# Value products of eight heads in one step, two steps a batch of tokens; attention turned two slots later

## The chip, the core and the metric

The program runs on one core of one Trainium2 chip. Time is device time in microseconds of one launch. The engines are TensorE (PE in the profile, its weight loads PEld), VectorE (DVE), ScalarE (ACT), GpSimd (POOL) and SyncE (SP), each with its own queue of instructions that it works off in order; they wait for one another at semaphores. Matmuls write to eight PSUM banks of 128 partitions by 512 floats, which DVE and ACT read.

## What is computed

Two transformer layers over 32 sequences of 256 tokens, 128 wide, in float32. Each adds to its input an attention and a feed-forward part, both taken from the same layer norm. The change lies in the second layer:

```python
xn = _layernorm(x, axis=-1)
x = x + _L1_attn_ref(xn, ...) + _L1_ffn_ref(xn, ...)

def _L1_attn_ref(x, Wqkv_w, Wqkv_b, out_w, out_b, distance_decay):
    B, S, E, H = (2, 256, 128, 16)
    qkv = (x @ Wqkv_w.T + Wqkv_b).reshape(b, s, 3, H, D).transpose(2, 0, 3, 1, 4)
    q, k, v = (qkv[0], qkv[1], qkv[2])
    scores = jnp.einsum('bhsd,bhtd->bhst', q, k) / jnp.sqrt(D)
    scores = scores * jnp.exp(-jnp.abs(distance_decay[0]) * dist)     # dist = |i - j|
    attn = jax.nn.softmax(scores, axis=-1)
    out = jnp.einsum('bhst,bhtd->bhsd', attn, v)
    return out.transpose(0, 2, 1, 3).reshape(b, s, e) @ out_w.T + out_b

def _L1_ffn_ref(x, wg, bg, Wgate, Wup, Wdown):       # 8 experts, the best 2 of each token
    ...
        g = xf @ Wgate[e].T
        u = xf @ Wup[e].T
        h = g * jax.nn.sigmoid(g) * u
        out = out + h @ Wdown[e].T * weights[:, e:e + 1]
```

So there are 16 heads of width 8 on each sequence of 256 tokens, and each token goes through two of eight experts, 128 to 512 to 128 wide.

## The kernel before

The first layer, the second layer's norm and the routing fill the span up to 593.9 us. What follows, to the end at 1720.4 us, is one stage in which attention and experts of the second layer run interleaved. It is the stage that the change is in.

**Batches and slots.** A batch is one sequence: 256 tokens, two tiles of 128. There are 32. In the first 7 (called FIRST) only attention is worked on, while GpSimd spreads the tokens' rows to expert order in DRAM. In the next 23 (MOE) six expert tiles of 128 rows each are worked on beside the attention of a batch. In the last 2 the experts' results are added to x instead. A batch has 16 slots, one a head. The bodies are laid out by `batches()` (L1286 to L1311): batch 0, a loop of 3 turns over two FIRST batches, the first MOE batch, a loop of 11 turns over two MOE batches (L1306), then the last two. Every engine has its own copy of this program, so every engine branches back once in two batches.

**A slot on TensorE** (L1513 to L1541). Slot s takes the scores of head s (L1519, two matmuls into one of two score banks); then turns head s-2 by four 128x128 transposes (L1481); then does what the table `SLOT_OPS` has for the slot; then what `TILE_OPS` has: `gu`, gate and up of an expert tile (L1459, eight 128x128 matmuls in float32, in slots 0, 3, 5, 8, 10, 12), or `yx`, its way down and the transpose of a later tile's rows (L1466, L1472, in slots 4, 6, 9, 11, 13, 15). In float32 each matmul of the program stands as two records in the trace; scores are in bfloat16 and have one.

**The bank `misc`.** All entries of `SLOT_OPS` go through one PSUM bank. TensorE fills it (semaphore `misc_full`), ACT or DVE empties it (`misc_free`), and TensorE waits for that before the next entry. The entries are: `pvN`, the product of the exponentials with v for a group N of four heads (L1489); ACT copies it to `ot` (L1563); `oTN`, its transpose back (L1504), from which DVE divides by the sum (L1695 reciprocal, L1697 product, both in `normalise`) into `at`; `aT`, the transpose of all of `at` (L1506), copied by ACT; `pr`, the product with the output weight (L1508), added to x by DVE (L1704); `nT`, `qk`, `v`, the same for the next batches' q, k and v (L1435, L1438, L1442). `BEFORE` lists the entries that belong to the batch before: a batch's last group of heads, its `aT` and its `pr` are worked off in the next batch. A batch has 13 entries.

**A slot on DVE** (`body`, in the code shown below): first what empties `misc` for the entries of the slot before; then `yx_copy` for a `yx` of the slot before (L1713, L1714), for which a later `gu` waits; then the mask and the row maximum of head s (L1757, two halves); then, if the slot before had a `gu`, its two products (L1677, L1679); then extra work in slots 1, 4, 13 and 15, in slot 15 `rest_a` (L1684). In a MOE batch GpSimd subtracts the row maximum of both halves (L1814), and then, for a `yx` of two slots before, sends the tile's rows to DRAM (L1829). ACT takes the exponential of a turned head (L1583) and the tanh of a `gu` (L1578), and copies bank `misc`. In FIRST batches ACT and DVE share the subtraction (L1589).

So head s travels: scores on TensorE in slot s, maximum on DVE, subtraction on GpSimd, transposes on TensorE in slot s+2, exponential on ACT. `pt` holds the exponentials of the last eight heads, in eight buffers.

## Time and profile before

| | us |
|---|---|
| time before, median of 3 runs | 1724.79 (1723.2 to 1730.83) |
| the profiled run | 1722.21 |
| its span | 1720.4 |
| of it, up to the first slot of batch 0 | 593.9 |
| 7 FIRST batches, 593.9 to 767.7 | 173.8 |
| 23 MOE batches, 767.7 to 1648.0 | 880.3 |
| an MOE batch, mean of the 10 in which DVE branches back, and of the other 13 | 38.66, 37.95 |
| last 2 batches and the end | 72.4 |
| busy: PE, DVE, POOL, ACT | 1402.4, 1258.9, 879.5, 730.4 |

The batches' starts are those of the first score matmul (L1519) of slot 0. The profiled run is 2.6 us under the median. A busy share is a mean over stages that have different limits, so the view to start from is one of single batches.

### The profile page before, as it was taken

Reading aid. Unit: us, or ns where it says so; the run is one execution under the profiler, and the core shown is the slowest. Engines: PE = TensorE matmul, PEld = TensorE weight load, DVE = VectorE, ACT = ScalarE, POOL = GpSimd, SP = SyncE. Lnnn points to the kernel's source line nnn. Section 1 sums busy time; section 2 is a strip of 40 time slices with the busy share of each in tenths; the row PEclk is TensorE's granted clock in tenths of the full one; section 3 lists DMA queues with packets and bytes.
Section 4 is the critical chain, followed back from the end, with each engine's and each line's share of the span. In section 5 each row is a group of like instructions: output and inputs, shape, how many; then the busy total and the mean of one; then the engine's idle time right before and its main releaser. Section 6 shows DMA issues by size and latency. Waiting matters only on the chain.

```text
span 1720.4 us, 41466 instructions
## 1 busy us (share of the span) xinstructions
PE 1402.4 (82%) x10969; PEld 1129.6 (66%) x10970; DVE 1258.9 (73%) x4102; ACT 730.4 (42%) x1472; POOL 879.5 (51%) x1235
## 2 busy tenths in 40 slices
PE   8882666665664388889999999999999999999976
PEld 5671444443463255568888888888888888888854
DVE  5747999999847477777667777776776677767757
ACT  2212333333232288884444444444444444444445
POOL 0002666666610677635555555555555555555545
PEclk9777788878755599999999999999999999999988
DMA  6000000000030355465566655556666555555666
GB/s 216 1 1 0 1 0 0 0 0 0 1 83 0 79 98 99 96 119 142 130 133 140 141 131 128 134 137 130 132 132 147 125 137 128 136 137 127 138 160 215
DMA packets 145909, 165.85 MB, mean 96 GB/s; under 512 B 16304, under 2 KB 95984, under 8 KB 145680
## 3 DMA queue, kind: packets, MB, share of 16 engines
q1 hardware_dynamic: 137040, 146.72, 37.5%
q0 software_dynamic: 8768, 18.11, 3.8%
q14 instruction: 78, 0.64, 0.2%
q8 instruction: 23, 0.38, 0.1%
HBM read 128.83 MB, written 35.94 MB: 96 GB/s over the span
## 4 chain that ended last, share of the span: by engine, by line
PE 45%; DVE 9%; issue 6%; ACT 3%; DMA 2%; DVEq 1%; SPq 1%; POOL 0%; ACTq 0%; POOLq 0%
PE bank L1459 15%; PE bank L1481 8%; PE bank L1489 6%; PE bank L1466 5%; PE bank L1519 5%; DVE sc L1757 3%; PE bank L1438 2%; DVE hh L1677 2%; ACT sc L1589 1%; ACT pt L1583 1%; PE bank L1504 1%; PE bank L1442 1%; PE bank L1508 1%; DMA wdm<-moe_slot_rows 1%; DMA kst<-qk_parts 1%
## 5 line engine op out<-in xcount | busy, mean ns | idle before, releaser
L1814 POOL TENSOR_SCALAR sc<-sc,rmx 128x256 f32<-128x256 f32 x768 | 384.9, 512 | 409.3 <-DVE rmx L1757 407.0
L1757 DVE CUSTOM_DVE_ANT_0 sc<-bank,decay 128x256 f32<-128x256 f32 x1024 | 386.5, 419 | 263.5 <-PE bank L1519 261.2
L1583 ACT ACTIVATE pt<-bank 128x512 f32<-128x512 f32 x512 | 305.0, 596 | 251.0 <-PE bank L1481 240.7
L1481 PE MATMUL bank<-ident,sc 128*128 128x128 f32 x2048 | 317.0, 276 | 7.3 <-POOL sc L1814 5.2
L1459 PE MATMUL bank<-yx,wst 128*128 128x128 f32 x2208 | 276.1, 278 | 5.6 <-DVE yx L1714 5.6
L1459 PEld LDWEIGHTS bank<-yx,wst 128*128 128x128 f32 x2208 | 258.9, 192 | 24.0 <-DVE yx L1713 10.2
L1481 PEld LDWEIGHTS bank<-ident,sc 128*128 128x128 f32 x2048 | 242.7, 142 | 25.7 <-ACT pt L1583 7.6
L1519 PE MATMUL bank<-kst,qst 96*128 96x256 bf16 x1024 | 200.7, 278 | 26.4 <-DMA kst<-qk_parts 15.7
L867 PE MATMUL bank<-wgu,f_xqT 128*128 128x352 f32 x256 | 114.8, 607 | 85.9 <-DVE f_hq L686 84.9
L1578 ACT ACTIVATE hh<-bank 128x512 f32<-128x512 f32 x138 | 82.5, 598 | 235.3 <-PE bank L1459 235.3
L1466 PE MATMUL bank<-wdm,hh 128*128 x1104 | 150.5, 279 | 9.0 <-issue 9.0
L1829 POOL DMA_INDIRECT moe_slot_rows<-yx,xr x138 | 140.0, 1015 | 29.0 <-issue 25.8
L1466 PEld LDWEIGHTS bank<-wdm,hh 128*128 128x128 f32 x1104 | 133.9, 191 | 24.1 <-issue 24.1
L1489 PE MATMUL bank<-pt,va 128*32 128x256 f32 x2048 | 139.1, 389 | 9.0 <-ACT nT L1563 3.8
L1833 POOL DMA_INDIRECT moe_x_rows<-y,slot x128 | 124.4, 972 | 42.4 <-issue 42.1
L867 PEld LDWEIGHTS bank<-wgu,f_xqT 128*128 128x128 f32 x256 | 61.4, 252 | 123.0 <-issue 109.7
L1519 PEld LDWEIGHTS bank<-kst,qst 96*128 96x128 bf16 x1024 | 93.4, 100 | 72.7 <-DVE rmx L1757 25.2
L1589 ACT ACTIVATE sc<-sc,rmx 128x256 f32<-128x256 f32 x200 | 94.9, 503 | 43.7 <-DVE rmx L1757 43.1
L814 ACT ACTIVATE f_sg<-bank 128x704 f32<-128x704 f32 x32 | 24.3, 758 | 192.9 <-PE bank L867 192.9
L1679 DVE SCALAR_TENSOR_TENSOR hh<-hh,bank 128x512 f32<-128x512 f32 x138 | 94.8, 687 | 4.8
L639 POOL TENSOR_TENSOR f_x<-f_x 128x512 f32<-128x512 f32 x16 | 27.2, 1702 | 132.6 <-DVE f_x L634 132.6
L1677 DVE SCALAR_TENSOR_TENSOR hh<-hh,bank 128x512 f32<-128x512 f32 x138 | 94.2, 683 | 0.0
(272 smaller groups left out, 2185.8 us busy)
## 6 DMA issues: line engine op xcount, KB each, us to landing
wst<-in_w_gate_t_dram SPq DMA_DIRECT2D x141, 256.0 KB, 2.9
wst<-in_w_up_t_dram SPq DMA_DIRECT2D x141, 256.0 KB, 3.6
qk_parts<-qkp SPq DMA_DIRECT2D x32, 384.0 KB
qst<-qk_parts SPq DMA_DIRECT2D x192, 64.0 KB
kst<-qk_parts SPq DMA_DIRECT2D x192, 64.0 KB
xr<-moe_x_rows SPq DMA_DIRECT2D x144, 65.0 KB, 3.2
xT<-in_h_t_dram SPq DMA_DIRECT2D x8, 512.0 KB, 8.7
y<-moe_slot_rows SPq DMA_DIRECT2D x8, 512.0 KB, 16.9
```

The source lines that it names most:

```text
L867: mm = pe.matmul(bank[2 * g + k][:, 0:FI], xqT[j][:, k * P:(k + 1) * P], wgu[:, g * FI:(g + 1) * FI], start=True, stop=True)
L1459: mm = pe.matmul(b[:, c * P:(c + 1) * P], wst[i % NW][:, o:o + P], yx[(i - 2) % NY][:, D:2 * D], start=True, stop=True)
L1466: mm = pe.matmul(G_BANK[:, 0:D], hh[i % 2][:, c * P:(c + 1) * P], wdm[:, bass.ds(col + c * D, D)], start=(c == 0), stop=(c == HC - 1))
L1481: mm = pe.transpose(T_BANK[u % 2][:, c * S + i * P:c * S + (i + 1) * P], sc[u % 4][:, i * S + c * P:i * S + (c + 1) * P], ident[:, :])
L1489: mm = pe.matmul(misc[i * VW:(i + 1) * VW, 0:S], va[j][:, (c * H1 + g * HG + i) * VW:(c * H1 + g * HG + i + 1) * VW], pt[(g % 2) * HG + i] ...
L1519: mm = pe.matmul(S_BANK[s % 2][:, i * S:(i + 1) * S], qst[j][:, s * S + i * P:s * S + (i + 1) * P], kst[j][:, s * S:(s + 1) * S], start=Tr ...
L1583: act.activation(pt[u % (2 * HG)][:, :], T_BANK[u % 2][:, :], ACT.Exp, scale=-1.0).then_inc(exped, 1)
L1677: dve.scalar_tensor_tensor(hh[i % 2][:, :], hh[i % 2][:, :], 1.0, g_bank(i, j)[:, :], ALU.add, ALU.mult).then_inc(h_half, 1)
L1757: ins = dve.tensor_tensor_reduce(sc[s % 4][:, i * S:(i + 1) * S], S_BANK[s % 2][:, i * S:(i + 1) * S], decay[:, i * S:(i + 1) * S], 1.0, - ...
L1814: pool.tensor_scalar(sc[s % 4][:, i * S:(i + 1) * S], sc[s % 4][:, i * S:(i + 1) * S], -1.0, rmx[:, q:q + 1], ALU.mult, ALU.add).then_inc( ...
L1829: pool.indirect_dma_start(slot_rows[:, :], bass.IndirectOffsetOnAxis(ap=xr[j][i][:, D:D + 1].bitcast(U32), axis=0), yx[i % NY][:, 0:D], No ...
L1833: pool.indirect_dma_start(x_rows[:, :], bass.IndirectOffsetOnAxis(ap=slot[:, t:t + 1], axis=0), y[:, t * RW:(t + 1) * RW], None).then_inc( ...
```

## The change

The heads are taken in two groups of eight in place of four groups of four. A value step `pv0` or `pv1` now fills the whole bank `misc`: for each half of the heads' group, the same 8 matmuls as before go to one half of the bank. ACT copies 128x512 in one instruction, in place of 128x256 twice; `oT` has four transposes; `normalise` has one reciprocal of 128x16 and two products. The number of matmuls and transposes in a batch stays. The entries of a batch are 9 in place of 13:

| slot | 2 | 3 | 4 | 5 | 6 | 7 | 8 | 9 | 10 | 11 | 12 | 14 | 15 |
|---|---|---|---|---|---|---|---|---|---|---|---|---|---|
| before | pv3 | v | oT3 | aT | pv0 | pr | oT0 | nT | pv1 | oT1 | qk | pv2 | oT2 |
| after | pv1 | v | oT1 | | aT | | pr | nT | pv0 | | qk | oT0 | |

So the first eight heads are multiplied in slot 10 and turned in slot 14, the last eight in slots 2 and 4 of the next batch, and the attention (`aT`) is turned in slot 6. `pt` has ten buffers, given out by the list `PT`. To make room, `rows_left` shrinks: three of the eight pieces of the last sums are loaded into the expert weights' buffers `wst`, for which SP waits for the last weights first (in the last batches alone).

```diff
@@ -1175,10 +1175,9 @@
-        SLOT_OPS = {2: ["pv3"], 3: ["v"], 4: ["oT3"], 5: ["aT"], 6: ["pv0"], 7: ["pr"], 8: ["oT0"], 9: ["nT"],
-                    10: ["pv1"], 11: ["oT1"], 12: ["qk"], 14: ["pv2"], 15: ["oT2"]}
+        SLOT_OPS = {2: ["pv1"], 3: ["v"], 4: ["oT1"], 6: ["aT"], 8: ["pr"], 9: ["nT"], 10: ["pv0"], 12: ["qk"], 14: ["oT0"]}
         OPENING = ("nT", "qk", "v", "nT", "qk")
-        BEFORE = ("pv3", "oT3", "aT", "pr")
+        BEFORE = ("pv1", "oT1", "aT", "pr")
...
         sc = [sbm(f"sc{j}", [P, BANK]) for j in range(4)]
-        pt = [sbm(f"pt{j}", [P, BANK]) for j in range(2 * HG)]
+        HP = 2 * HG
+        pt = [sbm(f"pt{j}", [P, BANK]) for j in range(HP + 2)]
+        PT = [0, 1, *range(4, HP + 2), 2, 3, *range(4, HP + 2)]
-        ot = sbm("ot", [P, S])
-        rz = sbm("rz", [P, QT * HG])
+        ot = sbm("ot", [P, 2 * S])
+        rz = sbm("rz", [P, QT * HP])
...
-        rows_left = sbm("rows_left", [P, NT // 2 * D])
+        rows_left = sbm("rows_left", [P, 2 * HID])
...
-        rows1 = [wdm[:, c * CW:(c + 1) * CW] if c < 4 else rows_left[:, (c - 4) * CW:(c - 3) * CW] for c in range(8)]
+        rows1 = [wdm[:, c * CW:(c + 1) * CW] if c < 4 else [*wst, rows_left][c - 4][:, :] for c in range(8)]
...
                         sp.wait_ge(n_copied, NB)
+                        for i in range(NW):
+                            sp.wait_ge(w_in[i], (MB * TPB // NW + 1) * 32)
                         for k in range(2):
...
                 def values(m, g, j):
-                    pe.wait_ge(exped, m * UNITS + (g + 1) * HG + EARLY)
-                    for c in range(2):
-                        for i in range(HG):
-                            mm = pe.matmul(misc[i * VW:(i + 1) * VW, 0:S],
-                                           va[j][:, (c * H1 + g * HG + i) * VW:(c * H1 + g * HG + i + 1) * VW],
-                                           pt[(g % 2) * HG + i][:, c * S:(c + 1) * S],
-                                           start=(c == 0), stop=(c == 1))
+                    pe.wait_ge(exped, m * UNITS + (g + 1) * HP + EARLY)
+                    for a in range(2):
+                        for c in range(2):
+                            for i in range(HG):
+                                u = g * HP + a * HG + i
+                                mm = pe.matmul(misc[i * VW:(i + 1) * VW, a * S:(a + 1) * S],
+                                               va[j][:, (c * H1 + u) * VW:(c * H1 + u + 1) * VW],
+                                               pt[PT[u]][:, c * S:(c + 1) * S], start=(c == 0), stop=(c == 1))
...
+                    if op[:2] == "oT":
+                        for k in range(2 * QT):
+                            mm = pe.transpose(misc[:, k * P:(k + 1) * P], ot[:, k * P:(k + 1) * P], ident[:, :])
+                        mm.then_inc(misc_full, 1)
+                        return
                     for k in range(QT):
-                        if op[:2] == "oT":
-                            mm = pe.transpose(misc[:, k * P:(k + 1) * P], ot[:, k * P:(k + 1) * P], ident[:, :])
-                        elif op == "aT":
+                        if op == "aT":
...
                     dst = {"nT": nT, "aT": atT, "pv": ot}[op[:2]]
                     act.wait_ge(misc_full, m + 1)
-                    act.activation(dst[:, :], misc[:, 0:S], ACT.Copy).then_inc(misc_free, 1)
+                    act.activation(dst[:, :], misc[:, 0:2 * S if op[:2] == "pv" else S], ACT.Copy).then_inc(misc_free, 1)
...
                 def exp(n, s):
                     u = (s - LAG) % UNITS
                     act.wait_ge(turned, n * UNITS + s - LAG + 1 + EARLY)
-                    act.activation(pt[u % (2 * HG)][:, :], T_BANK[u % 2][:, :], ACT.Exp, scale=-1.0).then_inc(exped, 1)
+                    act.activation(pt[PT[u]][:, :], T_BANK[u % 2][:, :], ACT.Exp, scale=-1.0).then_inc(exped, 1)
...
-                for op in ("pv3", "aT"):
+                for op in ("pv1", "aT"):
...
                 def normalise(m, i, u):
 
-                    o = misc[:, 0:QT * P].rearrange("p (k h w) -> p k h w", k=QT, w=VW)
-                    z = rz[:, :].rearrange("p (k h) -> p k h", k=QT)
+                    o = misc[:, :].rearrange("p (a k h w) -> p a k h w", a=2, k=QT, w=VW)
+                    z = rz[:, :].rearrange("p (a k h) -> p a k h", a=2, k=QT)
                     dve.wait_ge(misc_full, u + 1)
-                    dve.reciprocal(z, o[:, :, :, HD1]).then_inc(rz_done, 1)
-                    dve.wait_ge(rz_done, m * (H1 // HG) + i + 1)
-                    dve.tensor_tensor(at[:, :].rearrange("p (k h w) -> p k h w", k=QT, w=HD1)[:, :, i * HG:(i + 1) * HG, :],
-                                      o[:, :, :, 0:HD1], z.unsqueeze(3).broadcast_to((P, QT, HG, HD1)),
-                                      ALU.mult).then_inc(misc_free, 1)
+                    dve.reciprocal(rz[:, :], misc[:, :].rearrange("p (x w) -> p x w", w=VW)[:, :, HD1]).then_inc(rz_done, 1)
+                    dve.wait_ge(rz_done, m * 2 + i + 1)
+                    for k in range(QT):
+                        v = at[:, k * D + i * HP * HD1:k * D + (i + 1) * HP * HD1].rearrange("p (a h w) -> p a h w", a=2, w=HD1)
+                        ins = dve.tensor_tensor(v, o[:, :, k, :, 0:HD1], z[:, :, k, :].unsqueeze(3).broadcast_to((P, 2, HG, HD1)),
+                                                ALU.mult)
+                    ins.then_inc(misc_free, 1)
...
                 batches(dve, body, first_tiles, last_tile)
-                for op in SLOT_OPS[UNITS - 1]:
-                    out_op(NB - 1, op)
```

The order below is that in which instructions stand on an engine; the line numbers after the change are a few higher (L1757 becomes L1767, L1713 becomes L1723, L1703 and L1707 are the reciprocal and the product).

TensorE, slots 5 and 6 of a MOE batch, before (`at` is the attention, `wst` an expert's weights, `pt` the exponentials):

```order
L1519 MATMUL bank<-kst,qst 128x256 x2
L1481 MATMUL bank<-ident,sc 128x128 x4
L1506 MATMUL bank<-ident,at 128x128 x2
L1459 MATMUL bank<-yx,wst 128x128 x8
L1519 MATMUL bank<-kst,qst 128x256 x2
L1481 MATMUL bank<-ident,sc 128x128 x4
L1489 MATMUL bank<-pt,va 32x256 x8
```

and after:

```order
L1527 MATMUL bank<-kst,qst 128x256 x2
L1485 MATMUL bank<-ident,sc 128x128 x4
L1463 MATMUL bank<-yx,wst 128x128 x8
L1527 MATMUL bank<-kst,qst 128x256 x2
L1485 MATMUL bank<-ident,sc 128x128 x4
L1514 MATMUL bank<-ident,at 128x128 x2
```

The transpose of the attention has moved from ahead of the gate and up products to behind them, and the value step of slot 6 is gone.

DVE, the end of the MOE loop, slots 14 and 15 of its second batch, before:

```order
L1752 REGISTER_ALU
L1757 ISA sc,rmx<-bank,decay 128x256
L1757 ISA rmx 128x1
L1757 ISA sc,rmx<-bank,decay 128x256
L1757 ISA rmx 128x1
L1683 REGISTER_ALU
L1684 TENSOR_TENSOR qk<-qk,qkp 128x512
L1306 REGISTER_ALU
L1306 COMPARE_AND_BRANCH
```

and after:

```order
L1703 RECIPROCAL rz<-bank 128x16
L1704 ISA
L1707 TENSOR_TENSOR at<-bank,rz 128x64 x2
L1762 REGISTER_ALU
L1767 ISA sc,rmx<-bank,decay 128x256
L1767 ISA rmx 128x1
L1767 ISA sc,rmx<-bank,decay 128x256
L1767 ISA rmx 128x1
L1691 REGISTER_ALU
L1692 TENSOR_TENSOR qk<-qk,qkp 128x512
L1308 REGISTER_ALU
L1308 COMPARE_AND_BRANCH
```

The division of a group of heads now stands between the maxima of slots 14 and 15, ahead of the branch.

DVE, the head of the MOE loop, slot 0, before:

```order
L1306 ISA
L1695 RECIPROCAL rz<-bank 128x8
L1696 ISA
L1697 TENSOR_TENSOR at<-bank,rz 128x2x32
L1709 ISA
L1712 ISA
L1713 COPY yx<-bank 128x128
L1714 TENSOR_SCALAR yx<-bank,xr_5 128x128
```

and after:

```order
L1308 ISA
L1722 ISA
L1723 COPY yx<-bank 128x128
L1724 TENSOR_SCALAR yx<-bank,xr_5 128x128
```

No division is left at the head of a batch. In all, the body of DVE's MOE loop, two batches, has 340 instructions before and 328 after, that of its FIRST loop 300 and 288.

## Rows read from the trace of the kernel before

**Rows 1.** Windows, a FIRST and an MOE batch: us, busy us by engine, clock, DMA.
```profile
693.00:718.00 25.00, 20.55 (x186) 14.36 (x184) 19.64 (x90) 21.65 (x50) 16.42 (x17) 1.00 0.49 95
1303.50:1341.40 37.90, 36.19 (x336) 31.52 (x334) 26.57 (x102) 16.30 (x30) 21.40 (x39) 1.00 0.59 136
```

**Rows 2.** PE timeline, slots 5 to 8: start, us, line, [idle before <-released by].
```profile
1008.55 2.02 PE L1459 MATMUL bank<-yx,wst 128*128 128x128 f32 x16 [0.26 <-DVE yx L1714]
1010.41 0.38 PE L1519 MATMUL bank<-kst,qst 96*128 96x256 bf16 x2
1011.17 1.07 PE L1489 MATMUL bank<-pt,va 128*32 128x256 f32 x16
1012.17 1.16 PE L1466 MATMUL bank<-wdm,hh 128*128 x8
...
1015.10 0.44 PE L1504 MATMUL bank<-ident,ot 128*128 128x128 f32 x2
1015.38 2.05 PE L1459 MATMUL bank<-yx,wst 128*128 128x128 f32 x16
1017.27 0.38 PE L1519 MATMUL bank<-kst,qst 96*128 96x256 bf16 x2
```

**Rows 3.** PE timeline, slots 11 and 12 of the same batch.
```profile
1023.66 1.06 PE L1466 MATMUL bank<-wdm,hh 128*128 x8
...
1025.92 1.13 PE L1438 MATMUL bank<-nT,wqkv 128*128 128x256 f32 x4 [0.43 <-DVE at L1697]
1026.89 1.95 PE L1459 MATMUL bank<-yx,wst 128*128 128x128 f32 x16
```

**Rows 4.** Waits of DVE over all MOE batches: us in total, times, longest.
```profile
DVE rz L1695 <- issue: 20.9, 10, 2.2
```

**Rows 5.** DVE timeline where one turn of the MOE loop ends.
```profile
1033.47 0.74 DVE L1684 TENSOR_TENSOR qk<-qk,qkp 128x512 f32<-128x512 f32 x1
1036.30 0.21 DVE L1695 RECIPROCAL rz<-bank 128x8 f32<-128x8 f32 x1 [2.09 <-issue]
```

**Rows 6.** Waits of PE over all FIRST batches: us in total, times, longest.
```profile
PE bank L1504 <- ACT ot L1563: 11.7, 7, 2.0
```

**Rows 7.** DVE timeline, slot 12, of the batch in rows 3.
```profile
1025.41 0.20 DVE L1695 RECIPROCAL rz<-bank 128x8 f32<-128x8 f32 x1
1025.65 0.22 DVE L1697 TENSOR_TENSOR at<-bank,rz 128x64 f32<-128x64 f32 x1
1026.06 0.34 DVE L1714 TENSOR_SCALAR yx<-bank,xr 128x128 f32<-128x128 f32 x1
```

**Rows 8.** ACT timeline, slots 2 and 3 of an MOE batch without the branch.
```profile
999.97 1.26 ACT L1583 ACTIVATE pt<-bank 128x512 f32<-128x512 f32 x2
1001.75 0.38 ACT L1563 ACTIVATE ot<-bank 128x256 f32<-128x256 f32 x1 [0.53 <-PE bank L1489]
```

**Rows 9.** POOL timeline, slot 14 to slot 0 ahead of it.
```profile
994.75 2.27 POOL L1814 TENSOR_SCALAR sc<-sc,rmx 128x256 f32<-128x256 f32 x4 [0.66 <-DVE rmx L1757]
997.18 1.02 POOL L1829 DMA_INDIRECT moe_slot_rows<-yx,xr  x1 [0.15 <-issue]
998.24 0.93 POOL L1814 TENSOR_SCALAR sc<-sc,rmx 128x256 f32<-128x256 f32 x2
```

**Rows 10.** PE timeline, slots 2 and 3 there.
```profile
999.99 0.60 PE L1481 MATMUL bank<-ident,sc 128*128 128x128 f32 x4
1000.62 1.07 PE L1489 MATMUL bank<-pt,va 128*32 128x256 f32 x16
```

**Rows 11.** DMA queues, 1033.08 to 1109.6, one turn from its branch: packets, MB, share.
```profile
q14 instruction: 5, 0.04, 0.2%
```

**Rows 12.** DMA queues, 1032.5 to 1033.08, up to that branch.
```profile
q14 instruction: 1, 0.01, 3.3%
```

**Rows 13.** DMA queues, 670 to 766, FIRST batches: all that are listed.
```profile
q1 hardware_dynamic: 7926, 5.81, 40.5%
q0 software_dynamic: 1888, 3.93, 16.0%
```

More of the change, by code:

```diff
@@ L1223, in build @@
         sc = [sbm(f"sc{j}", [P, BANK]) for j in range(4)]
-        pt = [sbm(f"pt{j}", [P, BANK]) for j in range(2 * HG)]
+        HP = 2 * HG
+        pt = [sbm(f"pt{j}", [P, BANK]) for j in range(HP + 2)]
+        PT = [0, 1, *range(4, HP + 2), 2, 3, *range(4, HP + 2)]
+        assert len(PT) == H1 == 2 * HP
         rmx = sbm("rmx", [P, 4 * QT])
-        ot = sbm("ot", [P, S])
-        rz = sbm("rz", [P, QT * HG])
+        ot = sbm("ot", [P, 2 * S])
+        rz = sbm("rz", [P, QT * HP])
         at = sbm("at", [P, QT * D])
```

## The prediction, made before the changed kernel was run

> **What bounds the kernel now.** I read, in this order, the windows of single batches, PE's timeline through one MOE batch, the waits of DVE and PE by stage, then DVE and POOL at the places where PE waits, and last the queues that fetch instructions. [rows 1] shows two regimes. An MOE batch takes 37.9 us, and PE is busy for all but 1.7 us of it; DVE has 26.6, POOL 21.4, ACT 16.3. So in these 23 batches what PE does, and the few places where it waits, sets the time. A FIRST batch takes 25.0 us with PE at 20.6 and ACT at 21.7: there the hand-overs between engines set it.
>
> In the MOE batch the reader is to see four kinds of loss in PE's rows. One is the value step itself, 1.00 us from its start to the next [rows 2]. The second is what stands around it: the `yx` behind it is busy 1.16 where another has 1.06 [rows 3], so .1 goes at the change from its 32-column matmuls to full ones, and I take as much ahead of it. The third are entries of bank `misc` that wait for DVE's division: `qk` waits .43 in slot 12. The fourth is DVE itself: `gu` of slot 5 starts when DVE's `yx` copy is done [rows 2], whatever stands ahead of it on PE.
>
> Ten of the batches hold DVE's branch. There DVE stops, released by nothing that the profile shows [rows 4], 2.1 us long between `rest_a` and the division [rows 5]. Those batches average 38.66 us against 37.95. So the stop costs .71 a batch, ten times.
>
> In FIRST batches PE waits in slot 15 for ACT's copy of the value product, 11.7 us in seven batches [rows 6], as that copy stands behind a split of q and k on ACT.
>
> **The change in an MOE batch without the branch**, slot by slot.
> Slots 6 to 8 take 6.86 us (1010.41 to 1017.27) [rows 2]. The value step goes (1.00) with the .1 on either side, `oT0` goes (.28), and the `gu` behind it is busy 1.95 again [rows 3] and not 2.05 (.1). `aT` comes in, two transposes, .2. Sum -1.4.
> Slot 10 has 16 matmuls a group where it had 8. The first eight cost 1.00, of which some .1 is the change that isn't paid twice: +.9.
> Slots 11 and 12: `oT1` is gone, and `qk` no longer waits for a division. Next is DVE: its `yx` copy stood behind the division, reciprocal .24 and product .2 [rows 7]. Without it the copy's second half, now from 1026.06 on, ends at 1025.96. `qk` started .05 after its division had ended; a `gu` has weights to load as well, and I take .25, so it starts at 1026.2 in place of 1026.89: -.65 (at .05 it would be -.9).
> Slots 4 and 5: `aT` leaves, but `gu` waits for DVE still [rows 2], and DVE's chain has a second product in it, .20 by [rows 7]: +.2.
> Slots 2 and 3: `v` waits for ACT's copy of the product. It is 128x512 now, and an exponential of that shape takes .60, where the copy takes .38 [rows 8]: +.2.
> Slots 13 to 2: PE loses the value step and `oT2` and has `oT0` with four transposes, so it comes to slot 2 about .9 us earlier. But DVE now divides between the maxima of slots 14 and 15: reciprocal .24 and two products of .20, +.62 by [rows 7]. All that hangs on the maximum of slot 15 comes later by that: POOL's subtraction, its send of a tile (1.02), its subtraction for slot 0 [rows 9]. That one ended at 999.17 and PE took the head at 999.99 [rows 10], so .8 us were free. They are used up: the subtraction ends at 999.8, and the last two transposes and the value step follow at 1000.15 in place of 1000.62. Then the step is .9 longer. Net +.4 at slot 3.
> Sum -1.4 + .9 - .65 + .2 + .2 + .4 = -.35. That is **-.35 a batch**, bounded by -1.0 (if nothing of POOL's chain is late) and +.3 (if PE also waits for it in slot 1). ACT's 128x512 copies, four transposes in slot 4 and one more wait of SP in the last batches lie under DVE's or PE's other work; if that cover is gone they cost up to .2 each.
>
> **The branch.** DVE's MOE loop has 340 instructions, its FIRST loop 300. In one turn of the MOE loop five fetches of instructions run, .04 MB together, that is 8 KB each [rows 11]; while the FIRST loop turns there are none at all [rows 13]. PE, ACT and POOL show no such stop where they branch. So a loop of 300 turns within what the engine holds, and one of 340 does not. Through the body the fetches come about once in 128 instructions, the last of them just ahead of the branch [rows 12], and two more follow behind the branch. I read it so: the engine holds a few such blocks, a fetch is called for one block ahead, and the old body's last one brings a block from beyond the loop, which throws out the loop's head. The new MOE body has 328, and the loop starts 15 instructions earlier in DVE's program, so that its end lies before the point that called for that block. So I expect that the loop stays resident and the stop goes, with a chance of some .7; rows show only 300 and 340, and 328 is nearer to the one that stops. If it goes, a batch with the branch becomes one without: -.71 -.35 = -1.05, ten times. If it stays, it comes behind the division and not before it; DVE's first maximum of slot 0 is then .2 later than now, no PE gain from slots 13 to 2 is kept, and the batch is +.3.
>
> The Trainium skill ("Runtime: NRT & Kernel Launch", "Instruction fetch mechanics") says that most engines hold 512 instructions in two pages of 256, and that a taken branch out of the two pages forces a fetch before execution goes on. The stop at the branch agrees with its second half. By the first, a body of 340 could lie in two pages already, and 12 instructions fewer would change nothing by themselves; the fetches here are of 8 KB, not 16 [rows 11]. That rule would give the case in which the stop stays, (B) below.
>
> MOE sum: 13 x -.35 - 10 x 1.05 = **-15**; with the stop, -4.6 + 3 = -2.
>
> **FIRST.** The wait of 1.67 a batch [rows 6] goes with `oT2`; with it two of four value steps' changes (.2 each) and .3 of ACT's copies. Against it stand ACT's 21.7 us of 25 [rows 1] and the division ahead of slot 15's maximum, .62, on the way to a subtraction. Bounds 0 and -2.1 a batch; nothing in the rows favours an end, and I take -1.05, **-7.3** in seven batches.
>
> **The last two batches.** They gain at the removed value steps as an MOE batch does, but the end is a plain chain: value step, copy, transposes, division, which grows by .9 + .2 + .2 + .2 = 1.5. Ahead of it some 2.3 go. **-.8**, between -3 and +2. The loads into the weights' buffers wait for weights that landed batches ago.
>
> Sum -15 - 7.3 - .8 = -23. The profiled run of 1722.2 would be 1699, and the median, 2.6 above it, **1701**.
>
> **Rivals.**
> (B) The stop stays. MOE -2, FIRST -7.3, last -.8: -10, **1714.7**. For it: 328 is near 340, and which blocks are held is read off two loops. Against it: the missing fetches of the FIRST loop.
> (C) Slower: the hand-over around the batch's end. The division of eight heads stands ahead of slot 15's maximum, and POOL's subtraction there is held up by `rest_a` (four halves take 2.27 [rows 9], where a pair takes .93: .4 lost). If the division pushes both the send of the tile and the subtraction of slot 0 behind `rest_a`, and `gu` of slot 0 can't cover it since PE arrives .9 earlier, then PE waits in slots 1 and 2 and the batch is +.75 and not -.35. It decides from +.37 a batch, where it eats the rest. With the stop kept, 23 x .75 - 8 = +9: **1734**. Against it: .8 us were free there, and only .6 is asked for.
> (D) The change does its part, but FIRST gives nothing, as ACT is full and takes the wait over: 1708. It is within the forecast's own range.
>
> **Chances.** Forecast .65 (of which D .1), B .25, C .10. About .5%, 8.6 us, is what a measurement of this kernel can tell from no change, so the bound is 1716.2. The forecast's case is all faster; B lies on the bound, more below than above; C is slower. Faster .75, same .16, slower .09. The range reaches from 1692 (the forecast with FIRST at -2.1 and MOE at -.4 a batch) to 1717 (B with its own spread).
>
> **What the profile after would show.** Step by step: slots 6 to 8 at about 5.45 us; `gu` of slot 12 some .65 earlier; a new wait of PE in slot 2 for POOL (L1481's successor), about 1 us or more in each MOE batch, in place of the waits for the division in slots 5 and 12; value steps of 1.9 us; MOE batches of 37.6, and the same width with the branch as without. No stop on DVE at the branch, and no row for instruction fetches within a turn. If 10 batches stay .7 to 2 us wider, B holds. In FIRST batches the wait for ACT's copy in slot 15 is gone, and they take about 23.9. What would make me wrong: a stop of DVE that moved rather than went; PE waits in slots 1 and 2 above 2 us; FIRST batches still at 25.

## The result: nine thousandths faster, and the profile after

| | before | changed | changed, a second time |
|---|---|---|---|
| median of the runs, us | 1724.03 | 1708.54 (1706.66 to 1712.89) | 1711.66 (1707.2 to 1715.99) |
| ratio to before, 95% interval | | .991 [.9883, .9937] | .9924 [.9894, .9954] |
| the profiled run, its span | 1722.21, 1720.4 | 1712.89, 1711.1 | 1714.19, 1712.5 |
| the stage begins at | 593.9 | 603.1 | 603.1 |
| 7 FIRST batches | 173.8 | 173.2 | 173.2 |
| 23 MOE batches | 880.3 | 862.3 | 861.9 |
| an MOE batch with DVE's branch, without | 38.66, 37.95 | 37.47, 37.47 | 37.46, 37.46 |
| last two batches and the end | 72.4 | 72.5 | 74.3 |

The changed kernel is 15.5 us faster by the medians; 23 were forecast. In the untouched first layer TensorE is granted half its clock for 64.9 us from about 53.5 us on in the changed kernel's two profiled runs, and for 44.4 us from about 66 us on in those of every other kernel here, where the stage begins 7 to 9 us earlier, and the single runs of several kernels, the one before too (1719 to 1725, and 1730 to 1732), lie in two groups about as far apart. So I compare from the stage's start on: 1126.5 us before, 1108.0 and 1109.4 after.

A width "with DVE's branch" is the mean of the ten batches behind a branch; a width "without" is the middle one of the other 13, here and in the table of experiments, as it was ahead of the prediction (37.95, where the mean is 37.97). The first MOE batch is wider than the others of its kernel in most kernels, here 38.06.

The windows of the changed kernel, two FIRST and two MOE batches; the second MOE batch starts with DVE's branch (us, then busy us of PE, PEld, DVE, ACT and POOL, granted clock, DMA share, GB/s):

```profile
649.40:673.68 24.28, 20.65 (x184) 14.06 (x185) 18.45 (x87) 20.99 (x47) 15.46 (x25) 1.00 0.48 89
673.68:699.97 26.29, 22.54 (x185) 14.43 (x185) 18.73 (x87) 21.10 (x47) 19.93 (x21) 0.94 0.47 96
1001.70:1039.20 37.50, 35.91 (x337) 31.58 (x336) 26.36 (x103) 16.00 (x28) 22.00 (x39) 1.00 0.62 136
1039.20:1076.60 37.40, 35.82 (x336) 31.51 (x334) 26.28 (x102) 16.00 (x28) 21.91 (x39) 1.00 0.60 137
```

The MOE batches answer to [rows 1] and are alike from the second on: branch or not makes no difference. The FIRST batches are not alike: one with the clock at 1.00 takes 24.28, its neighbour at .94 takes 26.29.

DVE's timeline over the end of a turn of the MOE loop, where [rows 5] had the stop:

```profile
1040.13 0.69 DVE L1692 TENSOR_TENSOR qk<-qk,qkp 128x512 f32<-128x512 f32 x1
1040.74 0.28 DVE L1723 COPY yx<-bank 128x128 f32<-128x128 f32 x1
```

The stop is gone: .61 from start to start, the length of the first. The DMA queues from 1001 to 1076, over one turn, all that are listed:

```profile
q1 hardware_dynamic: 8750, 9.47, 56.8%
q0 software_dynamic: 384, 0.79, 3.8%
```

No instruction fetch is left, where [rows 11] had five.

PE's timeline in slots 5 to 8, which answers to [rows 2]:

```profile
978.34 2.02 PE L1463 MATMUL bank<-yx,wst 128*128 128x128 f32 x16 [1.25 <-DVE yx L1724]
980.20 0.38 PE L1527 MATMUL bank<-kst,qst 96*128 96x256 bf16 x2
980.42 0.60 PE L1485 MATMUL bank<-ident,sc 128*128 128x128 f32 x4
980.86 0.38 PE L1514 MATMUL bank<-ident,at 128*128 128x128 f32 x2
...
985.63 0.39 PE L1527 MATMUL bank<-kst,qst 96*128 96x256 bf16 x2
```

Slots 6 to 8 take 5.43 us where they took 6.86. And `gu` of slot 5 now waits 1.25 us for DVE, in each of 23 batches.

PE's timeline in slots 2 and 3, which answers to [rows 10]:

```profile
1005.27 0.39 PE L1527 MATMUL bank<-kst,qst 96*128 96x256 bf16 x2
1005.93 0.79 PE L1485 MATMUL bank<-ident,sc 128*128 128x128 f32 x4 [0.28 <-POOL sc L1822]
1006.65 1.93 PE L1495 MATMUL bank<-pt,va 128*32 128x256 f32 x32
1008.52 0.39 PE L1527 MATMUL bank<-kst,qst 96*128 96x256 bf16 x2
```

In slot 2 the turned head waits for POOL's subtraction, which it did not before: it starts .66 us behind the scores and not .22. The value step takes 1.87 (1006.65 to 1008.52).

### The profile page after: what moved, and what is told of

Same layout as the page of the kernel before. It is cut to its first block, busy times and chain, and to the rows that moved or that the text cites. A ratio compares the mean times of both kernels' runs of the same rounds, so it can differ in the third digit from the quotient of the medians.

```text
span 1711.1 us, 40996 instructions
## 1 busy us (share of the span) xinstructions
PE 1403.1 (82%) x10969; PEld 1137.6 (66%) x10970; DVE 1237.0 (72%) x4038; ACT 720.6 (42%) x1408; POOL 888.9 (52%) x1235
## 4 chain that ended last, share of the span: by engine, by line
PE 41%; DVE 12%; issue 7%; ACT 2%; DMA 2%; DVEq 1%; POOL 1%; SPq 1%; POOLq 0%; ACTq 0%
PE bank L1463 13%; PE bank L1485 8%; PE bank L1495 7%; DVE sc L1767 5%; PE bank L1470 5%; PE bank L1527 4%; PE bank L1446 1%; PE bank L1442 1%; DVE yx L1724 1%; ACT pt L1591 1%; DVE hh L1685 1%; DVE at L1707 1%; POOL sc L1822 1%; ACT sc L1597 1%; DVE rmx L1767 1%
## 5 line engine op out<-in xcount | busy, mean ns | idle before, releaser
L1767 DVE CUSTOM_DVE_ANT_0 sc<-bank,decay 128x256 f32<-128x256 f32 x1024 | 388.4, 420 | 304.0 <-PE bank L1527 302.7
L1485 PE MATMUL bank<-ident,sc 128*128 128x128 f32 x2048 | 329.5, 280 | 20.9 <-POOL sc L1822 16.5
L1485 PEld LDWEIGHTS bank<-ident,sc 128*128 128x128 f32 x2048 | 237.9, 142 | 62.9 <-issue 20.4
L1837 POOL DMA_INDIRECT moe_slot_rows<-yx,xr x138 | 149.3, 1082 | 28.1 <-issue 24.6
L1470 PE MATMUL bank<-wdm,hh 128*128 x1104 | 145.8, 275 | 0.0
L1495 PE MATMUL bank<-pt,va 128*32 128x256 f32 x2048 | 130.7, 398 | 7.7 <-ACT nT L1571 5.0
L1495 PEld LDWEIGHTS bank<-pt,va 128*32 128x32 f32 x2048 | 62.5, 114 | 57.1 <-issue 16.4
L1687 DVE SCALAR_TENSOR_TENSOR hh<-hh,bank 128x512 f32<-128x512 f32 x138 | 94.8, 687 | 4.8
L639 POOL TENSOR_TENSOR f_x<-f_x 128x512 f32<-128x512 f32 x16 | 27.2, 1701 | 132.5 <-DVE f_x L634 132.5
```

The source lines that it names most:

```text
L1470: mm = pe.matmul(G_BANK[:, 0:D], hh[i % 2][:, c * P:(c + 1) * P], wdm[:, bass.ds(col + c * D, D)], start=(c == 0), stop=(c == HC - 1))
L1485: mm = pe.transpose(T_BANK[u % 2][:, c * S + i * P:c * S + (i + 1) * P], sc[u % 4][:, i * S + c * P:i * S + (c + 1) * P], ident[:, :])
L1495: mm = pe.matmul(misc[i * VW:(i + 1) * VW, a * S:(a + 1) * S], va[j][:, (c * H1 + u) * VW:(c * H1 + u + 1) * VW], pt[PT[u]][:, c * S:(c + ...
L1767: ins = dve.tensor_tensor_reduce(sc[s % 4][:, i * S:(i + 1) * S], S_BANK[s % 2][:, i * S:(i + 1) * S], decay[:, i * S:(i + 1) * S], 1.0, - ...
L1837: pool.indirect_dma_start(slot_rows[:, :], bass.IndirectOffsetOnAxis(ap=xr[j][i][:, D:D + 1].bitcast(U32), axis=0), yx[i % NY][:, 0:D], No ...
```

## The experiments

Nine kernels, each timed in three rounds against the kernel before the change, and the changed kernel once more. The widths of batches are those of each kernel's one profiled run. In all nine the stage begins at 594 to 596 us, in the changed kernel's profiles at 603.1, so it is the stages, and not the medians, that are to be set against the changed kernel's.

| kernel | median us | ratio [95%] | FIRST | MOE | with branch / without | last and end |
|---|---|---|---|---|---|---|
| shifted 16 | 1743.21 | 1.0123 [1.0083, 1.0164] | 174.7 | 897.3 | 40.97 / 37.47 | 73.5 |
| shifted 16, PE filled | 1727.29 | 1.0027 [1.0005, 1.0049] | 171.3 | 884.3 | 39.33 / 37.47 | 74.9 |
| before, shifted 80 | 1718.63 | .9981 [.9957, 1.0006] | 173.2 | 875.7 | 38.23 / 37.96 | 72.2 |
| FIRST filled | 1707.98 | .9917 [.9884, .9951] | 167.5 | 864.5 | 37.47 / 37.47 | 75.4 |
| attention turned in slot 5 | 1702.80 | .9869 [.9832, .9906] | 172.0 | 859.4 | 37.35 / 37.35 | 73.7 |
| division at the head | 1693.61 | .9833 [.9786, .9881] | 172.1 | 853.9 | 37.03 / 37.03 | 71.9 |
| and yx copied first | 1680.19 | .9737 [.9703, .977] | 172.7 | 840.8 | 36.46 / 36.46 | 70.9 |
| and nin later | 1676.98 | .9715 [.9677, .9753] | 171.1 | 835.8 | 36.26 / 36.26 | 73.1 |
| and FIRST filled | 1681.20 | .9738 [.968, .9796] | 172.0 | 835.8 | 36.28 / 36.28 | 73.3 |

### Is it the place of the loop, or its size?

DVE's first MOE batch stands ahead of the loop in its program. One instruction more in each of its 16 slots moves the loop by 16 and leaves it as it is:

```diff
                     for s in range(UNITS):
+                        if isinstance(n, int) and n == FREE:
+                            for _ in range(1):
+                                dve.sem_inc(dve_passed, 1)
```

> The changed kernel with 16 semaphore increments more on DVE in the first MOE batch, one a slot, which is ahead of the MOE loop. The loop's body keeps its 328 instructions and starts 16 later in DVE's program. Theory (place): the stop at DVE's branch hangs on where the body lies against the points at which the engine calls for a block of 128 instructions; 16 later a third such point falls into the body again, so the 2 to 3 us stop is back at the 10 turns, five 8 KB instruction fetches a turn, and the MOE batches with the branch are .7 to 1.1 us wider: the run is 7 to 11 us slower than the changed kernel. Rival (size): 328 fits where 340 didn't, the place doesn't matter: no stop, all MOE batches 37.47, within 1 us of the changed kernel.

The stop is back. Waits of DVE over the MOE batches, then DVE's timeline at one branch, then PE's behind it:

```profile
DVE yx L1723 <- issue: 23.6, 10, 2.4
```

```profile
883.73 0.69 DVE L1692 TENSOR_TENSOR qk<-qk,qkp 128x512 f32<-128x512 f32 x1
886.73 0.29 DVE L1723 COPY yx<-bank 128x128 f32<-128x128 f32 x1 [2.31 <-issue]
```

```profile
885.54 0.60 PE L1485 MATMUL bank<-ident,sc 128*128 128x128 f32 x4
888.02 0.39 PE L1527 MATMUL bank<-kst,qst 96*128 96x256 bf16 x2 [1.87 <-DVE rmx L1770]
888.45 1.06 PE L1485 MATMUL bank<-ident,sc 128*128 128x128 f32 x4
889.43 3.18 PE L1495 MATMUL bank<-pt,va 128*32 128x256 f32 x32
892.55 0.39 PE L1527 MATMUL bank<-kst,qst 96*128 96x256 bf16 x2
```

The queue of instruction fetches in one turn, 884.2 to 962.8:

```profile
q14 instruction: 5, 0.04, 0.3%
```

Five fetches again, with the same 328 instructions in the body. So the place decides. But the price is far above what I expected: 3.5 us a turn and not .7 to 1.1, and the run is slower than the kernel before. PE waits 1.87 us for DVE's maximum, which it did not have to before, and the value step behind it takes 3.12 us (889.43 to 892.55) and not 1.87.

The converse, on the kernel before, with five instructions a slot:

```diff
                     for s in range(UNITS):
+                        if isinstance(n, int) and n == FREE:
+                            for _ in range(5):
+                                dve.sem_inc(dve_passed, 1)
```

> The kernel before with 80 semaphore increments on DVE in the first MOE batch, five a slot, ahead of the MOE loop, whose body stays at 340 instructions and starts 80 later. Theory (place): only two of the points at which a block is called for are left in the body, so the stop at the branch goes although the body is as long as before: ten MOE batches fall from 38.66 to 37.95, 7 us less; the increments lie in DVE's idle time of one batch and cost under 2 us. Rival (size): 340 is too long, the stop stays and the run is the same as before or 1 us slower.

DVE's timeline where a turn ends:

```profile
1034.28 0.73 DVE L1684 TENSOR_TENSOR qk<-qk,qkp 128x512 f32<-128x512 f32 x1
1034.94 0.19 DVE L1695 RECIPROCAL rz<-bank 128x8 f32<-128x8 f32 x1
```

The stop is gone with the body at 340, as the place has it. It gives 38.66 - 38.23 = .43 a batch, 4.6 us in the MOE stage with what is left, not 7; in the time it is 3.4 us, which the interval [.9957, 1.0006] doesn't part from nothing. A batch behind the branch stays .2 to .3 wider by itself. So of the 18.0 us that the change gains in the MOE batches 4.6 are the stop, and 875.7 - 862.3 = 13.4 are the value steps, waits and division moved. The split holds in this order alone: with the stop kept, the same change makes the MOE batches 897.3 - 880.3 = 17.0 us longer, and the stop is then worth 35.0.

### What does a stop cost after the change?

The shifted kernel once more, with work for PE while it waits. `misc` is free there, and `pv1` writes over it. The condition `j == 0` takes in the loop's first batch too, which has no branch ahead of it:

```diff
+                        if tiles and s == 2 and j == 0:
+                            pe.wait_ge(misc_free, use(n, "pv1"))
+                            for _ in range(16):
+                                pe.transpose(misc[:, 0:P], ident[:, :], ident[:, :])
                         pe.wait_ge(scored_max, n * UNITS + s - 1 + EARLY)
```

> The shifted kernel, in which DVE's stop at the branch is back, with 16 transposes of the identity more on PE in slot 2 of each MOE batch behind the branch, ahead of the scores that wait for DVE (1.87 us there); nothing reads them and they take 1.8 us. Theory: of the 3.5 us that the stop costs a turn, some 1.9 are the wait and 1.6 the half clock that PE is granted for 3.4 us behind it; with PE busy through the wait the clock stays at 1.0, and the ten batches with the branch fall from 41.0 to about 39.4, the run by some 15 us. Rival: all 3.5 us are hand-overs between DVE, POOL and PE; the added work changes nothing or makes the ten batches up to 1.8 us wider.

PE's timeline at the same branch:

```profile
886.00 1.91 PE L1528 MATMUL bank<-ident 128*128 128x128 f32 x16
888.21 0.39 PE L1531 MATMUL bank<-kst,qst 96*128 96x256 bf16 x2 [0.30 <-DVE rmx L1774]
888.64 0.81 PE L1485 MATMUL bank<-ident,sc 128*128 128x128 f32 x4
889.38 1.93 PE L1495 MATMUL bank<-pt,va 128*32 128x256 f32 x32
```

And the windows behind the stop, first without the filling work, then with it:

```profile
885.30:888.60 3.30, 1.39 (x12) 0.88 (x10) 1.87 (x11) 1.19 (x2) 1.78 (x3) 1.00 0.41 111
888.60:892.00 3.40, 3.40 (x29) 1.50 (x32) 2.62 (x9) 0.60 (x1) 2.96 (x6) 0.50 0.34 127
```

```profile
885.30:888.60 3.30, 3.00 (x26) 2.46 (x25) 1.68 (x9) 1.19 (x2) 1.59 (x3) 1.00 0.39 133
888.60:892.00 3.40, 3.36 (x43) 1.93 (x42) 2.96 (x10) 1.19 (x2) 2.96 (x6) 1.00 0.24 87
```

The value step starts at the same time, 889.38 against 889.43, though PE has done 1.8 us of useless work, and takes about 1.9 us again. With 1.39 us of work in the 3.3 us of the wait TensorE is granted 1.2 GHz for the next 3.4 us (clock .50), with 3.00 it keeps 2.4 GHz (1.00). The batch falls from 40.97 to 39.33. So of the 3.5 us a turn 1.64 are the clock, and the 1.86 that are left come with the wait. Adding work made the shifted kernel 16 us faster. Where PE doesn't wait it costs time: the loop's first batch, with no stop ahead, takes 38.77 with the transposes and 37.43 without.

A wait of this length doesn't always bring the clock down. This is a stretch of the kernel before, in slot 15 of a FIRST batch, where PE waits 1.61 us for ACT ([rows 6]):

```profile
714.90:718.00 3.10, 1.35 (x12) 0.78 (x8) 2.88 (x13) 2.57 (x7) 0.00 (x0) 1.00 0.08 26
```

PE is busy for 1.35 of 3.1 us, hardly more than the 1.39 of 3.3 ahead of the stretch at half clock, and the clock stays at 1.00 through the whole next batch. The ten stretches at half clock are turns of one loop in one profiled run, all at the same place of the turn, and not ten trials. What parts the two cases is open.

### Did the clock eat the gain of the FIRST batches?

In the changed kernel's trace the clock falls to one half in slot 1 or 2 of five FIRST batches, for 3.4 us each (6.8 in one). The first of the five, at 627.2, the kernel before has too, at 618.5; the other four it doesn't have. Ahead of one of them PE is busy for 4.1 of 6.3 us, in short pieces, where the kernel before had a value step; behind it follows the value step of slot 2:

```profile
672.00:678.30 6.30, 4.12 (x24) 2.08 (x24) 5.82 (x27) 5.37 (x13) 4.86 (x5) 1.00 0.13 42
678.38:681.90 3.52, 3.52 (x33) 1.40 (x33) 0.88 (x5) 1.63 (x4) 2.90 (x3) 0.52 0.48 169
```

The test fills PE there:

```diff
                         mm.then_inc(scores, 1)
+                        if kind == FIRST and s in (15, 0, 1, 2):
+                            for _ in range(4):
+                                pe.transpose(G_BANKS[0][:, 0:P], ident[:, :], ident[:, :])
                         if s >= LAG or not first:
                             turn(n, s)
```

> The changed kernel with four transposes of the identity more on PE, between the scores and the turned head, in slots 15, 0, 1 and 2 of FIRST batches, into a bank that FIRST doesn't use; nothing reads them. They are 16 times .11 us, 1.8 us of PE a batch, put where PE waits 3 to 4 us. Theory (clock): the FIRST batches gave back what the value steps saved because PE, idle between slots 14 and 2, is granted half its clock in the long value step of slot 2 (4 of 7 batches, 3.4 to 6.8 us each). With PE kept busy there the clock stays at 1.0 and the four batches of 24.9 to 26.3 fall to some 24.3 to 24.8: FIRST 3 to 5 us shorter than the changed kernel's 173.2. Rival (work): the widths come from ACT and DVE, or the added PE work pushes the turned heads back: FIRST the same or up to 5 us longer.

Windows of two FIRST batches:

```profile
643.00:667.20 24.20, 21.80 (x202) 16.04 (x200) 18.29 (x87) 20.98 (x46) 17.57 (x28) 1.00 0.53 95
667.20:691.30 24.10, 21.66 (x201) 16.03 (x200) 18.30 (x87) 20.98 (x46) 18.31 (x20) 1.00 0.54 103
```

FIRST takes 167.5 us, 5.7 less, and behind its first slots no stretch is at half clock. So in this kernel the clock did eat it. The time of the run hardly shows it (.9917 against .991 and .9924): the first MOE batch (40.07 for 38.06) and the end came out 2 to 3 us longer in this profile, each with a stretch at half clock of its own, 3.4 us at 765.3 and 20.5 us from 1649.4 on. With the first MOE batch counted in, 3.7 of the 5.7 us are left. In the last kernel of this study the same filling gave nothing: FIRST 172.0 against 171.1, one dip left where there were two, right at the passage to the MOE batches. So one test of two bears the filling out, each by a single profile.

The changed kernel as it is, again:

> The changed kernel once more, unchanged. In the profiled run the stage began at 603.1 us, where the kernel before and all others began at 594 to 596, and in four FIRST batches PE was at half clock. Theory: the late start is that one execution, in which the clock fell at 53.7 us and not at 65.5, so the stage begins at 594 to 597 here; the half clock in FIRST batches comes with the change, so at least two such dips are there again and FIRST stays at 171 to 175 us. Rival: the late start belongs to the changed kernel, and it is at 600 or more again; or FIRST falls to 168 to 170 without dips.

Four dips in FIRST again (654.1, 701.9, 729.2 and 753.1) besides the one that the kernel before has too (626.8), and FIRST at 173.2: they come with the change. The stage began at 603.1 again, where I had expected 594 to 597, so that half of the rival came true in both profiles. The six times of this kernel run from 1707.2 to 1716.0, and only the profiled ones show where the stage begins. Whether the change makes the early fall of the clock more frequent is open.

### The division ahead of slot 15's maximum

```diff
-        SLOT_OPS = {..., 12: ["qk"], 14: ["oT0"]}
+        SLOT_OPS = {..., 12: ["qk"], 15: ["oT0"]}
...
                 batches(dve, body, first_tiles, last_tile)
+                for op in SLOT_OPS[UNITS - 1]:
+                    out_op(NB - 1, op)
```

> The changed kernel with oT0 in slot 15 instead of 14, so that DVE divides the first eight heads at the head of the next batch, behind slot 15's maximum and rest_a, where the division of four heads stood before. Theory (hand-over): in the changed kernel the .65 us division ahead of slot 15's maximum delays POOL's subtraction, the send of a tile and the subtraction for slot 0, for which PE waits in slots 0 to 2; without it slots 13 to 2 fall from 11.22 by .3 to .6 us, 7 to 12 us in 23 batches. Rival: the division then stands ahead of slot 0's yx copy and maximum and delays these by as much, and the batch stays within .15 us of 37.47, or is wider.

37.03 a batch, .44 less, 8.4 us in the MOE batches; the rest of the way from 1708.5 to 1693.6 us is mostly the stage's start, 594.0 for 603.1. PE in slot 2:

```profile
994.18 0.38 PE L1527 MATMUL bank<-kst,qst 96*128 96x256 bf16 x2
994.40 0.80 PE L1485 MATMUL bank<-ident,sc 128*128 128x128 f32 x4
995.13 1.93 PE L1495 MATMUL bank<-pt,va 128*32 128x256 f32 x32
```

Slot 2 took 3.23 us and takes 2.80. The wait ahead of its turned head, .66 from score to turn in the changed kernel, is .22 now. So the division ahead of slot 15's maximum is what cost the changed kernel .44 a batch.

### Turning the attention later

```diff
-        SLOT_OPS = {..., 4: ["oT1"], 6: ["aT"], 8: ["pr"], ...}
+        SLOT_OPS = {..., 4: ["oT1"], 5: ["aT"], 8: ["pr"], ...}
```

> The changed kernel with the attention turned in slot 5, ahead of the gate and up products, as before the change, and pr left in slot 8. Theory: gu of slot 5 waits 1.2 us for DVE's yx copy in every MOE batch, and the division that aT waits for ends .5 us before that copy, so aT fits into the wait; .2 us of PE go from slot 6: MOE batches at 37.25 to 37.5, 0 to 5 us less, so turning later brought nothing of the gain. Rival: aT needs the division, starts just behind it, and pushes gu back by .1 to .3 (slot 5 longer, slot 6 shorter): 37.4 to 37.8, 0 to 8 us more, so turning later was worth that.

PE in slot 5:

```profile
967.22 0.44 PE L1514 MATMUL bank<-ident,at 128*128 128x128 f32 x2 [0.59 <-DVE at L1707]
967.87 2.02 PE L1463 MATMUL bank<-yx,wst 128*128 128x128 f32 x16 [0.22 <-DVE yx L1724]
```

The transpose fits into the wait: slot 5 stays at 3.93, slot 6 loses .22, of which slot 8 gives .1 back. 37.35 against 37.47 a batch. Turned later, the attention costs .12 a batch, so that part of the change gives nothing; `pr`, which the change moved from slot 7 to 8, was left where it is and wasn't tested by itself.

### What PE still waits for

The 1.25 us in slot 5 are DVE's queue: nin copy, division, yx copy. Two edits on top of the division at the head, one after the other: in slot 5 DVE copies yx before it divides; nin is copied in slot 7.

```diff
                     for s in range(UNITS):
+                        if tiles and s == 5:
+                            yx_copy(n, TILE_OPS[4][0][1], j)
                         for op in SLOT_OPS.get((s - 1) % UNITS, []):
...
-                        if tiles and (s or not (isinstance(n, int) and n == FREE)):
+                        if tiles and s != 5 and (s or not (isinstance(n, int) and n == FREE)):
```

> The kernel with the division at the head of the batch, and in slot 5 DVE copies yx before it divides, not after. Theory: PE's 1.2 us wait for that copy in slot 5 is DVE's queue, in which the .65 us division stands ahead; with the copy first gu starts .6 us earlier, aT of slot 6 has time: MOE batches 37.03 to some 36.4, 14 us less. Rival: the gain comes back as a wait for aT in slot 6 or for POOL and DVE in slots 6 to 8, and batches stay above 36.8.

```diff
-                        if s == 4 and not unused(n, "nT"):
+                        if s == 7 and not unused(n, "nT"):
                             norm_next(n + 2)
```

> The same with the copy of the next input (nin) moved from slot 4 to slot 7 on DVE. Theory: its .2 us stand ahead of the yx copy too: MOE batches .2 less again, 4 to 5 us. Rival: PE's own work or the tanh of slot 3's gu is what is late then, no change.

PE's and DVE's timeline in slot 5 of the kernel with both:

```profile
962.94 2.02 PE L1463 MATMUL bank<-yx,wst 128*128 128x128 f32 x16 [0.49 <-DVE yx L1724]
```

```profile
962.14 0.28 DVE L1723 COPY yx<-bank 128x128 f32<-128x128 f32 x1
962.35 0.34 DVE L1724 TENSOR_SCALAR yx<-bank,xr 128x128 f32<-128x128 f32 x1
962.60 0.25 DVE L1703 RECIPROCAL rz<-bank 128x16 f32<-128x16 f32 x1
```

36.46 and then 36.26 a batch: .57 and .20 less, as expected, and nothing of it came back as a wait for `aT`. Of PE's wait in slot 5 .49 us are left. The kernel with both takes 1676.98 us, .9715 [.9677, .9753] of the kernel before the change.

> The same with the four transposes of the identity in slots 15, 0, 1 and 2 of FIRST batches, which nothing reads. Theory (clock): FIRST without a stretch at half clock and 3 to 5 us shorter, as it was in the changed kernel with them. Rival: the dips of FIRST are few in this kernel, and the added work costs what it gives, within 2 us.

No gain: FIRST at 172.0 for 171.1, and the interval of the time holds that of the kernel without the filling.

## Why the prediction was right, and where it was wrong

Right are direction and case: forecast 1701 in a range of 1692 to 1717, measured 1708.5. That is the time of (D), 1708, in which FIRST gives nothing; FIRST did give almost nothing, but not for the reason that (D) names. By its steps, an MOE batch without the branch:

| slots | forecast | measured |
|---|---|---|
| 6 to 8 | -1.4 | 6.86 to 5.43: -1.43 |
| 10 | +.9 | 3.64 to 4.50: +.86 |
| 11, 12 | -.65 | 5.89 to 5.28: -.61 |
| 4, 5 | +.2 | 5.89 to 6.03: +.14 |
| 3 | +.2 | 2.91 to 3.12: +.21 |
| 13 to 2 | +.4 | 10.89 to 11.21: +.32 |
| sum | -.35 | 37.95 to 37.47: -.48 |

The rows add to -.51, as does the mean width of the loop's batches without the branch (37.98 to 37.47).

**The ledger of the MOE batch** holds term by term. But the wait in slot 2 was mis-sized: .28 for POOL, .44 from scores to turned head, where I had looked for 1 us or more; that it is the division's, the kernel with it at the head shows. The missing part I had not seen: slot 0 takes 2.92 us for 2.45. Its turned head takes .76 us to the next group (1001.97 to 1002.73) for .44 before, and still .76 with the division at the head, so that isn't the division's. By the trace POOL's subtraction of that head ends at 1002.29, behind the start of the turn; that PE waits for its second half is my reading, and no run tests it.

**The branch.** That the stop would go, and that it goes by where the body lies and not by its length alone, held, and two kernels show it from both sides. With it, the MOE sum came to -18.0 for a forecast -15. The Trainium skill ("Runtime: NRT & Kernel Launch", "Instruction fetch mechanics") says that a taken branch out of the two pages held forces a fetch before execution goes on. The four kernels agree: the two that stop at the branch (2.09 us before the change, 2.31 shifted by 16) have five fetches a turn, the two that don't stop have none. I had taken the two pages of 256 of the Trainium skill for the case in which the stop stays. That was too quick, and the runs don't part that rule from my reading: a body of 328 or 340 lies in two such pages at some places and in three at others, so by the Trainium skill too a shift of 16 could bring the stop back. What the rows add is that the fetches are of 8 KB each. Where the blocks begin and end I have only inferred.

**The price of the stop, case B, was wrong by 28 us.** The step that failed: "If it stays, ... the batch is +.3", 1714.7 in all. Measured with the stop kept: 40.97 a batch where 38.66 had been, +2.3, and 1743.2. What I took over was the .71 (.43 by the shifted kernel before) that the stop cost before. That was what stuck out from a cover. These are the scores of slot 0 at the branch, before the change and in the shifted kernel:

```profile
1034.62 0.38 PE L1519 MATMUL bank<-kst,qst 96*128 96x256 bf16 x2
```

```profile
882.42 0.38 PE L1527 MATMUL bank<-kst,qst 96*128 96x256 bf16 x2
```

Before the change PE came there 1.15 us behind the start of DVE's last product ahead of the stop (1033.47), late by its own value step and the wait in slot 15; in the shifted kernel it came 1.31 us ahead of it (883.73). So of a stop of about the same length, 2.31 for 2.09 us, 1.86 now reach the batch, and they bring a mechanism that was in none of my cases, half the clock behind the wait, 1.64. So the sign of this change hung on where a loop lies, by a margin of under 16 instructions; I gave the wrong side of it .25, and priced it as still 10 us faster.

**FIRST was wrong.** "I take -1.05, -7.3 in seven batches": measured -.6 in both profiles. The wait of [rows 6] did go, and with the clock kept up FIRST takes 167.5, that is -6.3. I had ACT and the division for what could eat the gain. It was the clock: with the value step of slot 14 gone PE runs through slots 14 to 1 in short pieces, and in four of the seven batches, where it did not happen before, it is granted 1.2 GHz for a stretch in slots 1 to 3, where the long value step of slot 2 stands. The size was off as well: a FIRST batch at full clock takes 24.28 us, .6 less than its like before (24.7 to 25.1), and not the 23.9 that I had written; the first batch alone gives 2.8 (24.14 to 21.34).

**The last two batches.** Forecast -.8, measured +.1 and +1.9, 70.9 to 75.4 over all kernels; they hold stretches at half clock of 3.4 to 20.5 us that vary from kernel to kernel, and terms of 1 us can't be told there.

Sum: -18.0 - .6 + .1 = -18.5 from the stage's start for a forecast -23; the MOE batches gave 3 us more than forecast and so hid part of the 6.7 that FIRST fell short. The medians are 15.5 apart. That the difference lies in the first layer fits the later start of the stage, but no run but the profiled ones shows it.

## What to carry to other kernels

Price a stall by what is late next, at the time when the change is in: a stop of an engine that costs .4 us today can cost 3.5 once the work that covered it is gone. Where a loop is long, look for instruction fetches within its turns, and move it by a few instructions before believing a small difference between two versions. And when PE's work is merged into fewer, longer steps, look at the granted clock of the stretch ahead of each: the long step may be the one that runs at half speed, and filling the gap with useless matmuls can be the cheaper kernel. Try it and read the widths again: of three fillings here one gained 16 us, one shortened its own stage alone, and one gave nothing.

## What was not expected of the hardware

- 16 semaphore increments on DVE, executed once, made a program 35 us slower (1743.2 against 1708.5), by where the loop behind them lies.
- Behind a wait of 1.9 us on PE (1.39 us of work in 3.3 us where it was read) stood 3.4 us at half clock, at all ten branches of the run; 1.8 us of useless transposes in the wait took that away. Behind a wait of 1.6 us with 1.35 us of work in 3.1, in the kernel before, the clock stayed at 1.00.
- A body of 340 instructions turned without a fetch at one place, and one of 328 fetched five blocks of 8 KB a turn at another.
